# Selector, function tables, rounding of weights and last chunk: the first and last stretch of a macaron layer reordered

### What does this kernel compute?

```python
x = x + 0.5 * ffn(layernorm(x))       # x: 2 x 1024 x 128, float32
x = x + attn(layernorm(x))            # 16 heads of 8, causal, softmax
x = x + 0.5 * ffn(layernorm(x))

def ffn(x, ...):                      # 16 experts of width 64, top 2, and a shared one of 256
    gates = softmax(xt @ Wg.T); scores, inds = top_k(gates, 2); scores /= scores.sum(-1)
    h = silu(einsum('td,ehd->teh', xt, We_gate)) * einsum('td,ehd->teh', xt, We_up)
    y = sum over the two experts of (scores * h @ We_down)
    shared = silu(xt @ Ws_gate.T) * (xt @ Ws_up.T) @ Ws_down.T
    return y + sigmoid(xt @ Wsg.T) * shared
```

### What does the change do?

GpSimd clears the selector and writes the first of its three parts before the first layer norm's inverse root, and the other two after it. ScalarE runs a tiny activation on 128x4 elements (`load_table`) at three places, with the function that comes next; it rounds `wgh` before it evacuates the first transposed tokens, and takes the second layer's first tanh ahead of the exponentials of unit 10. TensorE starts the first gate product with one low part ready and waits for the second ahead of the up product. In the last chunk the last but one low part (`TAIL`) is subtracted by VectorE, the last hidden slice has a buffer of its own, and evacuation, transposes, addition and store are done in two halves of 256 tokens, in two PSUM banks.

```diff
         neg_half = sb("neg_half", [P, TC])
+        table_probe = sb("table_probe", [P, TC])
         mask = sb("mask", [P, P], BF16)
...
+        TAIL = NCH * NF - 2
+        def hidden(use, g):
+            return hid[:, 8, :] if use == 1 and g == TAIL + 1 else hid_h[:, g % 2, :]
         spare0 = oT[:, 0, :, :].rearrange("p n t -> p (n t)")
...
         const_step = sem("const_step")
+        neg_half_done = sem("neg_half_done")
         ident_done, iota_done, sel_done = sem("ident_done"), sem("iota_done"), sem("sel_done")
...
         out_stored = sem("out_stored")
+        hl_tail_ready = sem("hl_tail_ready")
+        yT_half_ready, yb_half_psum, y_half_added = sem("yT_half_ready"), sem("yb_half_psum"), sem("y_half_added")
...
                     load_stack(1, N - 1, range(CB))
-            for c in range(NCH):
+            for c in range(NCH - 1):
                 sp.wait_ge(ffn_sems[1]["y_added"], c + 1)
                 sp.dma_start(out_v[:, c * TC:(c + 1) * TC, :], xs(c)).then_inc(out_stored, 16)
-            sp.wait_ge(out_stored, NCH * 16)
+            sp.wait_ge(y_half_added, 1)
+            sp.dma_start(out_v[:, NT - TC:NT - TC // 2, :], x[:, NT - TC:NT - TC // 2, :]).then_inc(out_stored, 16)
+            sp.wait_ge(ffn_sems[1]["y_added"], NCH)
+            sp.dma_start(out_v[:, NT - TC // 2:, :], x[:, NT - TC // 2:, :]).then_inc(out_stored, 16)
+            sp.wait_ge(out_stored, (NCH + 1) * 16)
...
-            pool.memset(neg_half[:], -0.5)
+            pool.memset(neg_half[:], -0.5).then_inc(neg_half_done, 1)
             step(pool.memset(ident[:], 0.0))
...
                                pattern=[[-1, P]], channel_multiplier=1).then_inc(ident_done, 1)
+            routed = sel[0:3 * NR, 0:E * MH // P, :].rearrange("r f (s m) -> r f s m", m=MH)
+            shared = sel[0:3 * NR, E * MH // P:NF, :]
+            def select(part):
+                pool.affine_select(out=routed, in_=routed, compare_op=ALU.not_equal, fill=1.0, base=-NR * part,
+                                   pattern=[[-P // MH, E * MH // P], [-1, P // MH], [0, MH]], channel_multiplier=1)
+                step(pool.affine_select(out=shared, in_=shared, compare_op=ALU.not_equal, fill=1.0,
+                                        base=-NR * part - E, pattern=[[0, SH // P], [0, P]], channel_multiplier=1))
+            step(pool.memset(sel[:], 0.0))
+            select(0)
             s = ffn_sems[0]
...
             pool.memset(cT[:], 0.0).then_inc(cT_zeroed, 1)
-            step(pool.memset(sel[:], 0.0))
-            routed = sel[0:3 * NR, 0:E * MH // P, :].rearrange("r f (s m) -> r f s m", m=MH)
-            shared = sel[0:3 * NR, E * MH // P:NF, :]
-            for part in range(3):
-                pool.affine_select(out=routed, in_=routed, compare_op=ALU.not_equal, fill=1.0, base=-NR * part,
-                                   pattern=[[-P // MH, E * MH // P], [-1, P // MH], [0, MH]], channel_multiplier=1)
-                step(pool.affine_select(out=shared, in_=shared, compare_op=ALU.not_equal, fill=1.0,
-                                        base=-NR * part - E, pattern=[[0, SH // P], [0, P]], channel_multiplier=1))
+            select(1)
+            select(2)
             pool.tensor_copy(identb[:], ident[:]).then_inc(sel_done, 1)
...
                 pool.wait_ge(s["hh_ready"], g + 1)
-                pool.tensor_tensor(hl[:, g % 2, :], hid_h[:, g % 2, :], hh[:, g % 2, :].bitcast(F32), ALU.subtract)\
+                pool.tensor_tensor(hl[:, g % 2, :], hidden(ffn_sems.index(s), g), hh[:, g % 2, :].bitcast(F32), ALU.subtract)\
                     .then_inc(s["hl_ready"], 1)
...
                     low_h(s, c * NF + f - 2)
-            low_h(s, NCH * NF - 2)
             low_h(s, NCH * NF - 1)
...
                     ge(act, self.s["h_used"], g - 1)
-                    act.activation(hh[:, g % 2, :], hid_h[:, g % 2, :], ACT.Copy).then_inc(self.s["hh_ready"], 1)
+                    act.activation(hh[:, g % 2, :], hidden(self.use, g), ACT.Copy).then_inc(self.s["hh_ready"], 1)
...
                     ge(act, self.s["yb_psum"], c)
-                    act.activation(yT, ps[:, Y_BANK, :], ACT.Copy).then_inc(self.s["yT_ready"], 1)
+                    if self.use == 1 and c == NCH - 1:
+                        half = CH // 2
+                        act.activation(yT[:, 0:half], ps[:, Y_BANK, 0:half], ACT.Copy).then_inc(self.s["yT_ready"], 1)
+                        act.activation(yT[:, half:], ps[:, Y_BANK, half:], ACT.Copy).then_inc(yT_half_ready, 1)
+                    else:
+                        act.activation(yT, ps[:, Y_BANK, :], ACT.Copy).then_inc(self.s["yT_ready"], 1)
...
+            def load_table(function):
+                act.activation(table_probe[:], neg_half[:], function)
             first = Ffn(ffn_sems[0])
+            act.wait_ge(neg_half_done, 1)
+            load_table(ACT.Silu)
             high(wrh[:], wr_in, wr_loaded)
             first.norm(0)
+            high(wgh[:], wg_in, wg_loaded)
             first.evac_xT(0)
-            high(wgh[:], wg_in, wg_loaded)
             high(wuh[:], wu_in, wu_loaded)
...
             first.run(side0, side0_after)
+            load_table(ACT.Exp)
             evac_v(NCH - 2)
...
                         second.evac_lgT(0, FRONT_BANK2)
+                    if u == 10:
+                        second.tanh(0)
                 for place, heads in enumerate(tiles_of(u)):
...
                     evac_o(2 * N - 1)
-                if N == NN - 1 and u == 10:
-                    second.tanh(0)
+            load_table(ACT.Silu)
             evac_o(2 * NN - 1)
...
                     pe.matmul(y, wdl[:, f, :], high, start=False, stop=False)
-                    pe.wait_ge(self.s["hl_ready"], g + 1)
+                    if self.use == 1 and g == TAIL:
+                        pe.wait_ge(hl_tail_ready, 1)
+                    else:
+                        pe.wait_ge(self.s["hl_ready"], g + 1 - (self.use == 1 and g > TAIL))
                     pe.matmul(y, wdh[:, f, :], hl[:, f % 2, :], start=False, stop=f == NF - 1).then_inc(self.s["h_used"], 1)
...
             first.turn_logits(0)
-            pe.wait_ge(low_parts, 2)
-            first.up(0, 0)
+            pe.wait_ge(low_parts, 1)
+            first.up(0, 0, lambda: pe.wait_ge(low_parts, 2))
             pe.wait_ge(sel_done, 1)
...
             pe.wait_ge(second.s["y_added"], NCH - 1)
-            second.turn_y(NCH - 1)
+            pe.wait_ge(second.s["yT_ready"], NCH)
+            for half, bank, done in ((0, SIDE_BANK, yb_half_psum), (1, FRONT_BANK, second.s["yb_psum"])):
+                if half:
+                    pe.wait_ge(yT_half_ready, 1)
+                for t in range(half * TC // 2, (half + 1) * TC // 2):
+                    ins = pe.transpose(ps[:, bank, t * P:(t + 1) * P], yT[:, t * P:(t + 1) * P], ident[:])
+                ins.then_inc(done, 1)
...
                     dve.wait_ge(s["c_psum"], g + 1)
-                    ge(dve, s["hl_ready"], g - 1)
-                    dve.tensor_tensor(hid_h[:, f % 2, :], ps[:, c_bank(self.use, g), :], su[:, g % 3, :], ALU.mult).then_inc(s["h_ready"], 1)
+                    if not (self.use == 1 and g > TAIL):
+                        ge(dve, s["hl_ready"], g - 1)
+                    dve.tensor_tensor(hidden(self.use, g), ps[:, c_bank(self.use, g), :], su[:, g % 3, :], ALU.mult).then_inc(s["h_ready"], 1)
...
             second.run(lambda c, f, half: None, side1)
-            second.add_y(NCH - 1)
+            dve.wait_ge(second.s["hh_ready"], TAIL + 1)
+            dve.tensor_tensor(hl[:, TAIL % 2, :], hidden(1, TAIL), hh[:, TAIL % 2, :].bitcast(F32), ALU.subtract)\
+                .then_inc(hl_tail_ready, 1)
+            for half, bank, ready, done in ((0, SIDE_BANK, yb_half_psum, y_half_added),
+                                            (1, FRONT_BANK, second.s["yb_psum"], second.s["y_added"])):
+                dve.wait_ge(ready, 1 if half == 0 else NCH)
+                part = slice(half * TC // 2, (half + 1) * TC // 2)
+                dst = xs(NCH - 1)[:, part, :]
+                src = ps[:, bank, :].rearrange("p (t d) -> p t d", d=D)[:, part, :]
+                dve.tensor_tensor(dst, src, dst, ALU.add).then_inc(done, 1)
...
```

### What did one profiled run look like?

How to read it: one execution, slowest core, us unless ns; L and a number is a source line. 1 busy time by engine, 2 the same in 40 slices (tenths; PEclk the granted TensorE clock), 3 DMA queues, 4 the chain that set the end, 5 groups by cost and what they waited for, 6 DMA issues and landing times.

```text
span 488.6 us, 8494 instructions
## 1 busy us (share of the span) xinstructions
PE 442.0 (90%) x3045; PEld 238.8 (49%) x3064; DVE 368.6 (75%) x767; ACT 315.4 (65%) x625; POOL 185.4 (38%) x195
## 2 busy tenths in 40 slices
PE   1599999999995699999999898989898999999995
PEld 0367666676552323233333333332344777767773
DVE  2968767778868779898989898989536696776753
ACT  4454667575453778787878787878696546565542
POOL 6664645544552502121212122222312445454554
PEclk9999999999997899999999999999999999999998
DMA  8800000321653030202020110000000000000000
GB/s 255 185 7 13 1 2 0 109 65 37 208 186 122 25 116 2 89 1 83 7 65 25 53 36 3 1 3 1 2 1 1 1 1 2 1 23 21 1 21 22
DMA packets 21546, 21.99 MB, mean 45 GB/s; under 512 B 2944, under 2 KB 17152, under 8 KB 21504
## 3 DMA queue, kind: packets, MB, share of 16 engines
q1 hardware_dynamic: 21504, 21.45, 14.4%
HBM read 11.74 MB, written 9.44 MB: 43 GB/s over the span
## 4 chain that ended last, share of the span: by engine, by line
PE 71%; ACT 11%; DVE 8%; issue 5%; POOL 4%; DMA 1%; POOLq 0%; DVEq 0%; ACTq 0%
PE ps L954 15%; PE ps L940 10%; PE ps L740 7%; PE ps L742 6%; PE ps L741 6%; PE ps L907 6%; ACT pr L717 6%; PE ps L797 3%; PE ps L800 3%; PE ps L798 3%; PE ps L917 2%; PE ps L784 2%; POOL hl L456 2%; PE ps L846 2%; POOL rstd L417 2%
## 5 line engine op out<-in xcount | busy, mean ns | idle before, releaser
L717 ACT ACTIVATE pr<-ps 128x512 f32<-128x512 f32 (+2 forms) x320 | 153.9, 565 | 41.7 <-PE ps L954 23.7
L456 POOL TENSOR_TENSOR hl<-pr,hh 128x512 fp32r<-128x512 f32 x80 | 103.4, 1294 | 105.0 <-ACT hh L557 105.0
L1236 DVE TENSOR_REDUCE m<-ps 128x2 f32<-128x1024 f32 (+1 forms) x96 | 108.2, 1173 | 4.6 <-PE ps L907 4.2
L495 POOL TENSOR_SCALAR_AFFINE_SELECT pr<-pr 128x512 f32<-128x512 f32 x64 | 42.0, 661 | 157.6 <-ACT pr L717 157.6
L940 PE MATMUL ps<-Qs,Ks 50*128 50x512 bf16 (+3 forms) x384 | 90.3, 333 | 10.7 <-ACT pr L717 9.6
L1148 DVE TENSOR_TENSOR pr<-ps,pr 128x512 f32<-128x512 f32 x80 | 55.1, 689 | 56.3 <-ACT pr L527 47.4
L527 ACT ACTIVATE pr<-ps 128x512 f32<-128x512 f32 x80 | 47.7, 596 | 60.8 <-PE ps L742 60.0
L954 PE MATMUL ps<-pr,Vs 128*9 128x512 f32 (+3 forms) x768 | 80.8, 493 | 0.6 <-POOL pr L495 0.6
L907 PE MATMUL ps<-Ks,Qs 48*128 48x512 bf16 (+3 forms) x384 | 75.9, 337 | 5.7 <-DVE m L1236 4.3
L940 PEld LDWEIGHTS ps<-Qs,Ks 50*128 50x128 bf16 x384 | 26.6, 94 | 92.0 <-ACT pr L717 73.2
L1157 DVE TENSOR_TENSOR pr<-ps,pr 128x512 f32<-128x512 f32 x80 | 54.4, 681 | 1.7 <-POOL hl L456 0.9
(11 more groups left out here) (129 smaller groups left out, 626.9 us busy)
## 6 DMA issues: line engine op xcount, KB each, us to landing
rows<-oT SPq DMA_DIRECT2D x48, 128.0 KB
Qs<-rows SPq DMA_DIRECT2D x16, 256.0 KB, 3.6
Ks<-rows SPq DMA_DIRECT2D x16, 256.0 KB, 4.0
rows<-pads SPq DMA_DIRECT2D x2, 1024.0 KB, 9.5
out_dram<-x SPq DMA_DIRECT2D x4, 256.0 KB, 2.3
x<-in_x SPq DMA_DIRECT2D x1, 768.0 KB, 10.0
oT<-in_w_gate SPq DMA_DIRECT2D x1, 640.0 KB, 4.5
oT<-in_w_up SPq DMA_DIRECT2D x1, 640.0 KB, 6.0
```

What stands on the lines that cost most here:

```text
L456: pool.tensor_tensor(hl[:, g % 2, :], hid_h[:, g % 2, :], hh[:, g % 2, :].bitcast(F32), ALU.subtract)\
L717: act.activation(pr[:, U % NPB, h:h + n, 0:w], ps[:, st_bank(i), 0:n * w].rearrange("k (h q) -> k h q", h=n), ACT.Exp)\
L1236: dve.reduce_max(old[:, pair:HQ:PAIRS], ps[:, banks[0]:banks[1] + 1, 0:w], AX.X).then_inc(a_done, 1)
```

### What were the times without the change?

| quantity | before |
|---|---|
| median of three runs | 494.74 us (494.25 to 496.01) |
| profiled execution, its own time | 490.32 us |
| its span in the profile | 488.6 us |
| mean granted TensorE clock | 0.981 |
| busy: TensorE / VectorE / ScalarE / GpSimd | 90% / 75% / 65% / 38% |
| chain that ended last: TensorE / ScalarE / VectorE / GpSimd | 71% / 11% / 8% / 4% |

### What did the forecast say?

TensorE was taken to pace the first layer from about 23 us, VectorE and TensorE to share attention's limit. Savings of 2.1 + 0.6 + 0.6 + 1.2 = 4.5 us, less 0.7, gave 490.9 us, range 489.2 to 493.2.

### What happened to the run time?

The edit saved 1.8% of the run time.

The changed kernel takes 486.12 us (median of 4 runs, 485.86 to 486.25) against 494.56 us for the kernel before (4 runs, 494.25 to 496.01): 8.44 us faster, ratio 0.9823 with a 95% interval of 0.9803 to 0.9843.

What follows compares the result with a forecast made beforehand.

Steps and rivals of the forecast that it cites:

- Start: First layer's start: GpSimd rounds the down weights earlier, the gate-weight chain ends near 18.0 instead of 20.27 us; gain 2.1 us.
- the collision with GpSimd's rounding: First layer's start: VectorE's 128x8 conversion took 2.91 us, ending with GpSimd's down-weight rounding; after, score differences are blocked instead.
- The exponential's table load moved from 163 to 144 us: Before attention's first exponential: 1.28 us load leaves the chain of waits, delays GpSimd's inverse root about 0.5 us; gain 0.6.
- Second layer's start: At 373 us: a table load goes before the silu and the tanh comes 0.6 us sooner; together 0.6 us.
- Last chunk: Kernel's end: low part to VectorE, evacuation, transposes and addition in overlapping halves, smaller last store; 1.2 us in all.
- Evacuation, transposes and addition in halves: After the last product: two overlapping halves take about 1.95 us instead of 2.6 us.
- The smaller last store: At the kernel's end: a smaller last store saves perhaps 0.2 us.
- The low part that went to VectorE: Last chunk: one of GpSimd's two back-to-back low parts moves; the last still waits for its rounded half; 0.3 us.
- Loss in the attention stretch: Attention, where VectorE and TensorE share the limit: some of the gain gets lost, 0.7 us taken off.
- The strongest way to the other side: Earlier down-weight rounding also hits subtractions before the first product, and the 145 us load delays the last projection 1.28 us: about 496.5 us.

Runs made afterwards that it cites:

- The start alone: Kernel before with only the selector earlier, gate weights rounded earlier and first gate product with one low part ready: 489.64 us against 494.32 us.
- the tables alone: Kernel before with only the three tiny table-loading activations and the earlier tanh: 489.46 us against 494.32 us.
- the two together: Kernel before with the start and table parts of the change, without the changed last chunk: 487.02 us against 494.75 us.
- The exponential's table load alone: Kernel before with only the exponential's table load moved to 145 us: 489.57 us (4 runs) against 494.64 us.

### Why was the prediction wrong?

The main cause of the measured outcome is TensorE's granted clock, which doubled the gain. The change takes about 4.2 us off the path, as the two profiled executions show it (490.32 and 486.14 us), and in addition the kernel rarely meets the lower clock that most runs of the kernel before met, worth the other 4.2 us of the 8.4. What shows it: the same program of before took 490.0 to 490.6 us in the 7 of 25 runs with a mean granted clock of 0.981 and 494.2 to 496.4 us in the 15 with 0.961 to 0.972. With 35 unused products put into TensorE's waits, the kernel before got 5.3 us faster (489.11 against 494.43 us), and the changed kernel with 28 such products was 4.5 us ahead of it (484.64 us), not 8.4.

- **Start, forecast 2.1 us.** The prediction said that the collision with GpSimd's rounding would move from the conversion of 128x8 elements to the score differences, and the chain would end near 18.0 us. Right: the difference of 128x4 elements took 2.43 us beside GpSimd's 2.90 us, and the conversion ended at 18.07 us. TensorE's transposes of the tokens' weights came 2.19 us sooner. In the profiled execution of after only 1.0 us were left at the end of the first layer, because the clock rose near 26.7 us as before while the work stood 2 us earlier, and more of it ran at half clock. When it rises differs from execution to execution: over five traces of kernels with the old start and five with the new one, 2.0 us were left (142.12 and 140.11 us). The Trainium skill ("SBUF — State Buffer", section "SBUF: two separate sides") says that VectorE and GpSimd share a port pair under an exclusive lock, which a VectorE operation takes in a mode with two ports or, against a GpSimd operation that reads SBUF, with two inputs in SBUF, and that the one that comes second is blocked for the other's whole instruction. This case's trace agrees: the difference has two inputs in SBUF, and both tiny operations ended with GpSimd's subtraction, within 0.04 us. Which mode the conversion ran in, no trace shows.
- **The exponential's table load moved from 163 to 144 us, forecast 0.6 us.** It was read as 1.28 us saved and about 0.5 us lost at GpSimd's inverse root. The loss measured 0.75 us, which leaves 0.5 us, but 1.3 us were gained from the first layer's last slice into attention (51.79 instead of 53.13 us), and 1.4 us with the load put back. The trace of after shows less half clock behind TensorE's shorter wait (a granted clock of 0.91 instead of 0.81 from 166 to 184 us). Mis-sized for want of a clock term. A kernel with all the table moves but nothing else shows how it can miss: there the same way took 53.5 us.
- **Second layer's start, forecast 0.6 us.** The silu's table load goes ahead of the silu, and the tanh comes sooner. Measured 0.75 us by the two profiled executions (6.95 instead of 7.70 us), and 1.9 us against an execution in which the old code met the lower clock there (8.88 us).
- **Last chunk, forecast 1.2 us.** Measured 1.1 us behind the last rounded slice (7.87 to 6.75 us). Evacuation, transposes and addition in halves, forecast at about 0.65, took 1.73 instead of 2.56 us. But 0.46 us of this is the clock: the last transposes took 1.09 us in the profiled execution of before and 0.63 us in four of six traces with the old last chunk, where the same way took 2.10 us, so the halves alone give 0.4 us. The smaller last store, forecast at 0.2, gave 0.3 us (2.74 to 2.44 us from the last addition to the end). The low part that went to VectorE, forecast at 0.3, gave 0.2 us ahead of this: the last two slices are rounded 1.06 us apart instead of 1.29.
- **Loss in the attention stretch, taken off at 0.7 us.** There was none: 176.71 and 176.75 us.
- **The step that failed.** The prediction took 4.5 us of savings, read from an execution of 490.32 us, less 0.7 us, off a median of 494.74 us. It did not ask why the profiled execution was 4.4 us quicker than the median of the same program. The savings were right for that execution (4.2 measured, 3.8 forecast), but the median stood for runs with more work at half clock around three waits of TensorE that the change shortens (for the gate weights at the start, for the first exponential at 163 us, for the second layer near 372 us). That is a term of 4.2 us put at nothing. An execution of 493.52 us, of a kernel that is the one before up to the last chunk, shows it: a clock of 0.62 instead of 0.81 between 166 and 184 us and of 0.79 instead of 1.00 after 372 us, and 2.6 and 1.2 us more in the stretches around them, beside 0.7 us at the start.
- **The strongest way to the other side**, that the earlier subtraction on GpSimd would collide with VectorE's subtractions in front of the first product, did not come: the first gate product began at 13.59 us instead of 15.13 us.

What stays open: which part keeps the clock up. The start alone gave 4.7 us, the tables alone 4.9 us, the two together 7.7 us, so they overlap. At the second layer the traces point to the table moves: of five traces with the old order there two had the lower clock, of five with the new order none. The exponential's table load alone still left a run at 497.2 us, and taken out of the changed kernel it cost only 0.5 us. The changed kernel has four runs, all within 0.4 us; with start and tables alone one of six runs was still at 492.7 us, so a rare longer run of the changed kernel is likely. An execution of before at 495.7 us or more was never traced, and three of ten runs of the kernel before with filled waits stayed at 494.5 to 495.7 us unexplained, two of them at a mean clock of 0.980.

### What carries over to other kernels?

Before savings read from a trace are taken off a median, compare the profiled execution's own time and mean granted clock with those of the timed runs; a gap as large as the savings is a term of its own. A wait of TensorE between two dense stretches can cost itself and then some of the work behind it at half clock; here the shortening of several such waits was worth twice what one pair of traces showed. One execution is one draw: the 2.0 us of the start came out as 1.0 us in one pair. Products that nothing reads, placed in those waits, are a quick test of how much of a time is clock.

### What did the runs show of the hardware?

- One program on one core has several distinct times. The kernel before took 490.3, 491.8, 494.3 and 496.0 us (middles of four groups in 25 runs), with mean granted clocks of 0.981, 0.979, 0.965 to 0.972 and 0.961 to 0.969. The Trainium skill ("TensorE: Matmul & The Clock Gate", section "What's actually happening") says that the gate's check runs free of the kernel's start, so that one kernel can measure differently from run to run. The groups agree with that; no run here shows the mechanism itself.
- More work made a kernel faster: 35 products of 128x128x512 bf16 in TensorE's waits took 5.3 us off the median.
- The recorded granted clock can say 1.00 while the products go at half pace: in the kernel before they start 0.43 us apart until 26.57 us and 0.23 us apart from there, and the record says 1.00 throughout. In the changed kernel the same pace before 26.8 us is recorded as 0.50.
- The clock, at one of its two levels (2.4 GHz), fell to the other (1.2 GHz) around a wait of TensorE of 2.9 us at 148 us and again behind one of 2.2 us at 163 us, and the granted share of the 18 us that followed the second wait was 0.62 in one execution and 0.81 in another of the same code up to there.
- A vector operation on 128x4 elements took 2.43 us beside a GpSimd subtraction on 128x1280 elements, against 0.17 us alone in the second layer.
